# Window attention: attended values made row half by row half

### What is the reference?

```python
x = x + conv(_gn(x), w_qkv, w_proj)
# conv: windows of N = 49 tokens, nh = 4 heads of hd = 32
qkv = jnp.einsum('bcxy,oc->boxy', xw, w_qkv)
scores = jnp.einsum('bnhd,bmhd->bnmh', q, k) * scale
attn = jax.nn.softmax(scores, axis=-1)          # over the heads
out = jnp.einsum('bnmh,bmhd->bnhd', attn, v)
out = jnp.einsum('bchw,oc->bohw', out, w_proj)
```

### What was edited?

The loops over pairs (`a`) and windows of a pair (`j`) are exchanged in `attend`, which makes 60 of the 64 units: first all pairs of row half 0 into bank 0, then all of row half 1 into bank 1. The wait for two residual additions becomes one wait for one addition ahead of each half. The last four units keep `attend_in`, in the old order.

```diff
+            def attend_half(u, banks, j):
+                rows = slice(j * HALF, j * HALF + N)
+                for a in range(PAIRS):
+                    for h in range(NH):
+                        mm = pe.matmul(banks[h * HD:(h + 1) * HD, j, a * N:(a + 1) * N],
+                                       values[rows, u % RING, a, h * HD:(h + 1) * HD],
+                                       att[rows, u % RING, h, a * N:(a + 1) * N],
+                                       start=True, stop=True)
+                return mm
+
             def attend(u):
 
                 pe.wait_ge(s_att, 1).then_inc(s_att, -1)
-                pe.wait_ge(s_res, 2).then_inc(s_res, -2)
-                attend_in(u, ps_o)
+                for j in range(2):
+                    pe.wait_ge(s_res, 1).then_inc(s_res, -1)
+                    mm = attend_half(u, ps_o, j)
+                mm.then_inc(s_o_ps, 1)
```

### What did one profiled run look like?

The page is one execution under the profiler, slowest core; times in us unless marked ns, Lnnn a source line. Parts: engine busy times, 40 slices in busy tenths (PEclk is TensorE's granted clock), DMA queues, the critical chain, the costliest instruction groups (busy, mean ns, idle before and its releaser), DMA issues. The chain is left out here.

```text
span 632.8 us, 42067 instructions; the slowest of 8 cores (629.8 to 632.8 us)
## 1 busy us (share of the span) xinstructions
PE 567.5 (90%) x19227; PEld 523.0 (83%) x19227; DVE 529.6 (84%) x524; ACT 461.4 (73%) x707; POOL 388.2 (61%) x213
## 2 busy tenths in 40 slices
PE   0764178899999999999999999999999999999996
PEld 0563147799999999999999999999999999999984
DVE  2787874788888888888888889888888888888885
ACT  1001005888988888888888888888888988888872
POOL 9002003677777777777777777777777777777651
PEclk9976679999999999999999999999999999999998
DMA  8999920001333333333333333311111111111112
GB/s 233 334 328 328 330 96 1 1 0 51 103 102 102 102 103 102 102 102 102 102 103 102 102 102 102 102 52 51 51 51 51 51 51 51 51 51 51 51 52 103
DMA packets 13275, 64.84 MB, mean 102 GB/s; under 512 B 1472, under 2 KB 3392, under 8 KB 13248
## 3 DMA queue, kind: packets, MB, share of 16 engines
q1 hardware_dynamic: 13248, 64.56, 32.6%
HBM read 38.86 MB, written 25.69 MB: 102 GB/s over the span
## 5 line engine op out<-in xcount | busy, mean ns | idle before, releaser
L309 POOL TENSOR_TENSOR att<-expd,rden 128x1568 f32<-128x1568 f32 x63 | 197.3, 3132 | 143.4 <-ACT rden L404 143.4
L284 POOL TENSOR_TENSOR xn_low<-pixels,xn_high 128x784 fp32r<-128x784 f32 x64 | 119.8, 1873 | 46.9 <-ACT xn_high L333 46.9
L708 DVE TENSOR_REDUCE smax<-ps_scores 128x392 f32<-128x1568 f32 x64 | 114.0, 1781 | 11.7 <-PE ps_scores L514 11.7
L715 DVE TENSOR_TENSOR expd<-smax,ps_scores 128x1568 f32<-128x1568 f32 x64 | 114.4, 1788 | 2.2
L514 PE MATMUL ps_scores<-queries,keys 32*64 32x49 f32 x8448 | 103.5, 231 | 13.4 <-issue 10.3
L725 DVE TENSOR_REDUCE den<-expd 128x392 f32<-128x1568 f32 x64 | 113.7, 1777 | 0.9 <-DVE expd L715 0.4
L514 PEld LDWEIGHTS ps_scores<-queries,keys 32*64 32x64 f32 x8448 | 95.0, 132 | 19.1 <-issue 14.9
L524 PEld LDWEIGHTS ps_out<-att,values 49*32 49x32 f32 x7936 | 78.5, 105 | 26.3 <-issue 26.3
L394 ACT ACTIVATE expd<-expd 128x1568 f32<-128x1568 f32 x64 | 95.8, 1498 | 0.9 <-DVE expd L715 0.9
L737 DVE TENSOR_TENSOR att_out_low<-ps_out,att_out_high 128x784 fp32r<-128x784 f32 x60 | 58.5, 975 | 44.7 <-ACT att_out_high L413 44.7
L524 PE MATMUL ps_out<-att,values 49*32 49x49 f32 x7936 | 85.4, 213 | 7.9 <-issue 4.3
(11 more groups left out here) (81 smaller groups left out, 953.1 us busy)
## 6 DMA issues: line engine op xcount, KB each, us to landing
pixels<-x SPq DMA_DIRECT2D x47, 784.0 KB, 19.9
out<-pixels SPq DMA_DIRECT2D x30, 784.0 KB, 5.3
out<-pixels SPq DMA_DIRECT2D x8, 196.0 KB, 2.0
pixels<-x SPq DMA_DIRECT2D x4, 196.0 KB, 21.4
w_qkv<-w_qkv_t SPq DMA_DIRECT2D x1, 192.0 KB, 8.2
w_proj<-w_proj_t SPq DMA_DIRECT2D x1, 64.0 KB, 8.4
group<-group_mean SPq DMA_DIRECT2D x1, 64.0 KB, 9.0
```

What stands on the lines that cost most here:

```text
L284: pool.tensor_tensor(xn_low[:, u % RING, :], unit_pixels(u), plain(xn_high[:, u % RING, :]), ALU.subtract).then_inc(s_low, 1)
L309: pool.tensor_tensor(att[:, u % RING, :, :].rearrange("p h n -> p n h"), expd[:, u % EXPS, :, :], rden[:, u % EXPS, :].unsqueeze(2).broadc ...
L708: dve.tensor_reduce(smax[:, :], ps_s[:, :, 0:PN].rearrange("p h n -> p n h"), AX.X, ALU.max).then_inc(s_max, 1)
L715: dve.tensor_tensor(expd[:, u % EXPS, :, :], smax[:, :].unsqueeze(2).broadcast_to([P, PN, NH]), ps_s[:, :, 0:PN].rearrange("p h n -> p n h ...
```

### How long did it take before?

| | |
|---|---|
| time, median of 3 runs (lowest, highest) | 636.72 us (635.74, 661.24) |
| the profiled execution: its time, its span | 634.58 us, 632.8 us |
| granted clock of the cores | 0.965 to 0.970 |
| PE busy | 567.5 us (90%) |
| DVE busy | 529.6 us (84%) |
| ACT busy | 461.4 us (73%) |
| POOL busy | 388.2 us (61%) |
| L524, the attended values' matmuls | x7936, 85.4 us busy |
| L514, the scores' matmuls | x8448, 103.5 us busy |

### Faster or slower?

Change in run time: +1.1%.

| | before | after |
|---|---|---|
| time, median (lowest to highest) | 636.22 us (635.52 to 661.24), 5 runs | 644.13 us (641.88 to 706.12), 5 runs |
| ratio, 95% interval | | 1.0113 [1.009, 1.0135] |
| span of the profiled core | 632.8 us | 640.1 us |
| median span of the cores 0 to 3, 4 to 7 | 631.4, 631.5 us | 638.6, 637.9 us |
| granted clock, same cores | 0.968, 0.967 | 0.969, 0.968 |

The account below looks back on a forecast made before the run. The prediction took TensorE to bound the kernel, busy 297.71 of 300 us. Lost concurrency less the earlier start, 60 x (0.23 - 0.1), made 8 us more: 644 us, range 627 to 688 us.

Parts of the forecast that it names:

- The term for lost concurrency: Attended values on TensorE: four tiles taking turns instead of eight, 12 to 13 ns a matmul, 0.23 us more a unit.
- lower bound of 10 ns for four places: Attended values, row half by row half: only four tiles take turns, so at least 41/4 = 10 ns each.
- The term for the earlier start: Start of the attended values, behind residual additions: the split wait could save up to 304.66 against 304.45; half taken, 0.1 us.
- a change of tile shape: Between the last full-array matmul and the attended values' first weight load: if this is waited for, the split wait saves nothing.
- The rival by which the supply of instructions sets the pace: Attended values: instruction supply, not tiles, sets the 10.7 ns average; only the earlier start counts, 9 us less, 628 us.
- The slow side, 690 us: Attended values: a tile also holds still for its weight load, 18 ns each, 0.9 us more a unit, 690 us.

### Why was the prediction right, and where its sizes were off?

- **The cause.** The change is slower because the new order lets only four places of TensorE's array (one row half by four column groups) take turns where eight did. The 128 matmuls of a unit took 1.17 us from first to last start before and 1.42 us after: 0.25 us more in each of 60 units, on an engine that was already busy 297.7 of 300 us. An earlier start gave back 0.12 us a unit. With the new order alone, and the old single wait, the kernel took 646.66 us beside 634.39 for the kernel before. With the heads cut two by two, so that two places took turns, it took 708.11 us (one run) and half as many matmuls were in progress: 22 ns from start to start in the steady parts, where four places gave 11 ns, so that each place took one about every 44 ns in both.
- **The term for lost concurrency.** The prediction said 0.23 us more a unit for the loss of half the places; it was 0.25, of which the order alone makes 0.21 and the split wait 0.04, a price that the prediction did not have. Its distances between starts, 10.7 ns before and 12 to 13 after, were both too long: they divide 1.37 us by 128, and the 1.37 us hold the 0.2 us that the last matmul takes to end. From start to start it was 9.2 ns before and 11.2 after. The difference is untouched by that, as the same 0.2 us stand in both. Its 40 to 50 ns for one matmul of 49 columns held (44 measured), but does not follow from its 0.145 us for one of 128 columns, which would give 55 ns: that figure had the same tail in it. Those start 0.112 us apart, which gives 43 ns. The 41 ns in its lower bound of 10 ns for four places came from none of its rows either.
- **The term for the earlier start.** The prediction left open whether the attended values wait for the residual additions or for a change of tile shape, and took half of the difference, 0.1 us. The additions are shown to be part of it: the start came 0.12 us earlier with the split wait, and the same amount earlier in a kernel that kept the old wait and the old order here, but whose slower scores left the additions done 0.28 us ahead of the start. The other 0.09 us over the 0.18 us between full-array matmuls stayed in both cases. The change of tile shape may be what costs them, but no run varied it, and the weight loads do not wait for the recorded end of the last full-array matmul, as the prediction thought possible: they came 0.01 us after it before, and 0.07 us ahead of it after (306.08 against 305.81 + 0.34 = 306.15). With the split wait and the halves still alternating for most of a unit, the kernel took 631.80 us, 0.5% less than the 634.39 us beside it.
- **The sum.** Predicted 60 x (0.23 - 0.1) = 8 us, 644 us; measured 60 x (0.248 - 0.125) = 7.4 us by the terms, 7.2 us by the ratio, and 644.13 us (by the ratio 643.4). The mechanism was right in the main. That the sum comes so close is luck in part: both terms were about 0.02 us too small and cancel, and the 0.1 us was half of a difference between two explanations, not a reading.
- **The rival by which the supply of instructions sets the pace.** It said that the order would cost nothing; it cost 12 us alone. It is not quite empty: with eight places 44 ns each would allow 5.5 ns, and 9.2 were measured. In the kernel before, 32 starts of a unit follow 7.2 ns apart (229 ns), the next eight take 149 ns, and from there eight take 67 ns in most stretches, 8.3 ns each; the scores, whose tiles have another shape, have stretches of the same 67 ns.
- **The slow side, 690 us** (a little outside the prediction's own range, which ended at 688), had each place held also by its weight load, 18 ns a matmul. The attended values don't show it (11.2 ns). The scores may: made by window half they had four places too, and four started every 59 ns instead of every 44. They differ in two ways, 32 rows by 64 columns of weights against 49 by 32; which of the two counts is open.
- **Places side by side.** With four places 20 matmuls were in progress, with two places 10 in the steady parts, each taking 0.2 us. The Trainium skill, TensorEngine Tiling (Array Packing), Key Properties, states that different tiles can load weights and multiply in parallel; the runs agree. Within one row half, weight loads (from 306.08) and matmuls (from 306.10) ran beside each other for the whole of the attended values. The Trainium skill, TensorE: Matmul & The Clock Gate, The mechanism, says in one sentence that a weight load overlaps running matmuls only when its row group differs, and in another that a load into the background weight buffer is pulled ahead as well; by the first, taken alone, loads and matmuls of one row half would take turns, and here the measurement decides against it. Row groups alone don't set the pace either: the scores made window half by window half still went over all four row groups, in one column half, and took 1.76 us a unit where it was 1.33.

### What carries over to other kernels?

When small matmuls share the array, the loop order is a resource: put next to each other the matmuls that sit at different places, over all places there are, and don't loop over one row half or column half at a time. Here that order cost 12 us in the attended values and 22 us in the scores. A wait for part of a buffer can still be split: run only a little of the free half ahead of the second wait (here two pairs of eight were enough), then alternate. A group's busy time divided by its count misleads for matmuls that overlap; take the distance from first to last start, or the number in progress in a short slice.

### What did the runs show of the hardware?

- A float32 instruction of 49 columns with 32 columns of weights held its place for about 44 ns, with four places and with two; starts within a round of four places followed 7 ns apart. Eight, four and two places gave 9.2, 10.9 and 18.9 ns from start to start on average with the single wait, and 8.3, 11.2 and 22 ns in the steady stretches. Eight places fall short of 44/8 = 5.5 ns.
- With 64 columns of weights and 32 rows, four places gave 59 ns a round of four starts, where I had expected the same 44.
- From the last full-array matmul to the first small one it was 0.27 us with nothing left to wait for, 0.09 us more than the 0.18 us between full-array matmuls. That the change of tile shape is the reason is not shown.
- Where the set of places in use changed (the pair of heads, the row half), the starts came closer for a while, with 15 matmuls in progress instead of 10 for two places, and 26 instead of 20 for four. It looks as if work at the new places begins before the old ones are through.
